# An AdaLN-LoRA expert layer on one core: where the weighted lora sums and the token stacks are transposed

### What does this kernel compute?

```python
y = x @ Wc.T + bias_c + scale[id][:, None, None] * ((x @ A[id].T) @ B[id].T)
logits = y @ gate_w.T
weights, selected = top_k(logits, 2)
w_full = sum(one_hot(selected, 8) * softmax(weights)[..., None], axis=2)
low = einsum("bsd,erd->ebsr", y, lora_A)
out = x + y @ base_w.T + base_b + 2.0 * einsum("ebsr,eor,bse->bso", low, lora_B, w_full)
```

### What does the change do?

- VectorE transposes the weighted lora sums: per tile sixteen 32 x 32 blocks from `lw` into `lw_t` in SBUF. TensorE's two transposes per batch into a bank and the reads of that bank are gone.
- One TensorE transpose per batch takes both token stacks, in product A behind j = 1; both direct stack products follow behind j = 3, and ScalarE copies the stack once. The orders on ScalarE and VectorE around them are changed accordingly.
- In all batches but the first and the last, the first x quadrant of the next batch is split between the two weighted sums.
- SyncE stores only the rows of P from 16 on, and waits for these stores ahead of the loads that read them instead of ahead of the loop.
- In the last batch, product D comes behind all expert products but the last piece of tile 0; that piece is finished and stored in two halves, the last by ScalarE's queue.
- GpSimd clears the warm-up operand, which has 256 columns; there are 14 warm-up matmuls instead of 7.

```diff
-WARM_UP = 7
+WARM_UP = 14
-        warm = shared("warm", [P, 512], F32R)
+        warm = shared("warm", [P, 2 * P], F32R)
+        lw_t = sb("lw_t", [P, 2, P], F32)
...
+        cut = OUTS[2][0] + HALF // 2
+        LAST = [(0, 0, OUTS[1][1], 2), (1, 0, OUTS[1][1], 4), (1, OUTS[2][0], D, 5), (0, OUTS[2][0], cut, 6), (0, cut, D, 7)]
+        def store_piece(engine, n):
+            h, lo, hi, finals = LAST[n]
+            engine.wait_ge(s_free, STAGE_A + FINALS * (B - 1) + finals)
+            engine.dma_start(out[TILES - TPB + h, :, lo:hi], o_sb[:, h, lo:hi]).then_inc(s_store[h], 16)
...
             for part in (HI, LO):
-                sp.dma_start(p_dram[part, :, 0:W], as_f32(p_hl[:, part, :])).then_inc(s_pst, 16)
-                sp.dma_start(p_dram[part, :, W:CW], as_f32(p_hl[:, part, 0:DIRECT])).then_inc(s_pst, 16)
-            sp.wait_ge(s_pst, 64)
+                sp.dma_start(p_dram[part, R:P, 0:W], as_f32(p_hl[R:P, part, :])).then_inc(s_pst, 16)
+                sp.dma_start(p_dram[part, R:P, W:CW], as_f32(p_hl[R:P, part, 0:DIRECT])).then_inc(s_pst, 16)
...
                 sp.wait_ge(s_cfree, b + 1)
+                sp.wait_ge(s_pst, 64)
...
-            for n, (h, piece) in enumerate([(h, piece) for h in range(2) for piece in range(NB)]):
-                lo, hi = OUTS[piece]
-                sp.wait_ge(s_free, STAGE_A + FINALS * (B - 1) + n + 1)
-                sp.dma_start(out[TILES - TPB + h, :, lo:hi], o_sb[:, h, lo:hi]).then_inc(s_store[h], 16)
+            for n in range(len(LAST) - 1):
+                store_piece(sp, n)
...
+            pool.memset(as_f32(warm[:]), 1.0).then_inc(s_warm, 1)
...
-            def stack_copy(b, h):
-                act.wait_ge(s_tr, TPB * b + h + 1)
-                rows = slice(APART * h, STACK)
-                act.activation(stack[rows, :], ps[T_BANK][rows, 0:P], ACT.Copy).then_inc(s_stack, 1)
+            def stack_copy(b):
+                act.wait_ge(s_tr, b + 1)
+                act.activation(stack[:], ps[T_BANK][0:STACK, 0:P], ACT.Copy).then_inc(s_stack, 1)
...
-                split_high(act, lw_hl[:, h, HI, :], ps[W_BANK][:, 0:P]).then_inc(s_lwh, 1)
+                split_high(act, lw_hl[:, h, HI, :], lw_t[:, h, :]).then_inc(s_lwh, 1)
...
                 sum_high(b, S3, raw_s3, 2)
+                if first:
+                    token_stack_high(b, 1)
                 sum_high(b, S2, raw_s2, 3)
-                stack_copy(b, 0)
-                token_stack_high(b, 1)
                 sum_high(b, S4, raw_s4, 4)
+                if first:
+                    stack_copy(b)
+                else:
+                    token_stack_high(b, 1)
                 sum_high(b, S1, raw_s1, 4)
-                stack_copy(b, 1)
+                if not first:
+                    stack_copy(b)
...
                 weighted_high(b, 0)
+                between = not (first or last)
+                if between:
+                    next_quadrant_high(b, 0)
                 weighted_high(b, 1)
...
+            store_piece(act, len(LAST) - 1)
...
-            dve.memset(as_f32(warm[:]), 1.0).then_inc(s_warm, 1)
...
+            def transpose_weighted(b, h):
+                dve.wait_ge(s_lw, TPB * b + h + 1)
+                for i in range(0, P, 32):
+                    for c in range(0, P, 32):
+                        ins = dve.transpose(out=lw_t[c:c + 32, h, i:i + 32], in_=lw[i:i + 32, h, c:c + 32])
+                ins.then_inc(s_lwt, 1)
...
-                if not first:
-                    token_stack_low(b, 0)
+                token_stack_low(b, 1 if first else 0)
                 x_low(b, 4, S3, raw_s3)
                 x_low(b, 5, S2, raw_s2)
-                token_stack_low(b, 1)
                 x_low(b, 6, S4, raw_s4)
+                if not first:
+                    token_stack_low(b, 1)
                 x_low(b, 7, S1, raw_s1)
...
                 dve.tensor_tensor(o[1][2], half_sums(BANK_C), o[1][2], ALU.add).then_inc(s_acc, 1)
-                weighted_low(b, 0)
+                transpose_weighted(b, 0)
                 dve.wait_ge(s_acc, 6 * b + 2)
                 dve.tensor_tensor(o[0][2], o[0][2], u2[:], ALU.add).then_inc(s_acc, 1)
                 dve.tensor_tensor(o[1][1], o[1][1], u2[:], ALU.add).then_inc(s_acc, 1)
+                weighted_low(b, 0)
                 dve.wait_ge(s_prod, PRODS * b + 4)
                 dve.wait_ge(s_acc, 6 * b + 3)
                 dve.tensor_tensor(o[1][2], half_sums(BANK_D), o[1][2], ALU.add).then_inc(s_acc, 1)
+                transpose_weighted(b, 1)
+                between = not (first or last)
+                if between:
+                    x_low(b + 1, 0, *QUADRANTS[0])
                 weighted_low(b, 1)
...
+                if last:
+                    halves = [(o_sb[:, 0, lo:hi], ps[BANK_D][:, lo - OUTS[2][0]:hi - OUTS[2][0]])
+                              for _, lo, hi, _ in LAST[3:]]
+                    finals = finals[0:2] + finals[3:] + halves
...
-                pe.matmul(ps[W_BANK][:], warm[:, 0:P], warm[:], start=(n == 0), stop=(n == WARM_UP - 1))
+                pe.matmul(ps[W_BANK][:, 0:2 * P], warm[:, 0:P], warm[:], start=(n == 0), stop=(n == WARM_UP - 1))
...
-                ins = direct(b, 1, (A21, A22), between=[(3, lambda: transpose_stack(0))])
-                ins.then_inc(s_first, 1)
-                product(BANK_A, A11, B11, True,
-                        between=[(0, lambda: direct_stack_product(0)), (2, lambda: transpose_stack(1))])
+                direct(b, 1, (A21, A22)).then_inc(s_first, 1)
+                product(BANK_A, A11, B11, True, between=[(1, transpose_stacks), (3, direct_stack_products)])
...
-                product(BANK_B, S2, T2, True, between=[(0, lambda: direct_stack_product(1))])
+                product(BANK_B, S2, T2, True)
...
-                product(BANK_D, S1, T1, True, between=[(1, lambda: transpose_weighted(0))])
+                product(BANK_D, S1, T1, True)
                 pe.wait_ge(s_u1, b + 1)
-                product(BANK_A, A12, B21, False, between=[(3, lambda: transpose_weighted(1))])
+                product(BANK_A, A12, B21, False)
...
-                product(BANK_D, S4, B22, False)
+                if not last:
+                    product(BANK_D, S4, B22, False)
                 pe.wait_ge(s_lwl, TPB * b + 2)
...
-                    expert_products(h, [(2, half_sums(second_half))])
+                    if not (last and h == 0):
+                        expert_products(h, [(2, half_sums(second_half))])
+                if last:
+                    product(BANK_D, S4, B22, False)
+                    expert_products(0, [(2, half_sums(BANK_D))])
```

More of the change, by code:

```diff
@@ L152, in adaln_ffn @@
         lw = sb("lw", [P, 2, ER], F32)
-        sb("pad1", [P, 2 * KT * HALF - 3 * 2 * HT * P - 3 * D - 7 * P], F32)
+        lw_t = sb("lw_t", [P, 2, P], F32)
+        sb("pad1", [P, 2 * KT * HALF - 3 * 2 * HT * P - 3 * D - 9 * P], F32)
         wfb[0] = shared("wf0", [P, 2, KT, DIRECT], F32R)
@@ L403, in _ @@
                     load_residual(TPB * b + TPB + h, h)
-            for n, (h, piece) in enumerate([(h, piece) for h in range(2) for piece in range(NB)]):
-                lo, hi = OUTS[piece]
-                sp.wait_ge(s_free, STAGE_A + FINALS * (B - 1) + n + 1)
-                sp.dma_start(out[TILES - TPB + h, :, lo:hi], o_sb[:, h, lo:hi]).then_inc(s_store[h], 16)
+            for n in range(len(LAST) - 1):
+                store_piece(sp, n)
             for h in range(2):
-                sp.wait_ge(s_store[h], 16 * (B - 1 + NB))
+                sp.wait_ge(s_store[h], 16 * (B - 1 + sum(piece[0] == h for piece in LAST)))
         @block.gpsimd
@@ L577, in weighted_high, with next_quadrant_high @@
                 act.wait_ge(s_lwt, TPB * b + h + 1)
-                split_high(act, lw_hl[:, h, HI, :], ps[W_BANK][:, 0:P]).then_inc(s_lwh, 1)
+                split_high(act, lw_hl[:, h, HI, :], lw_t[:, h, :]).then_inc(s_lwh, 1)
+            def next_quadrant_high(b, n):
+                if n % 2 == 0:
+                    act.wait_ge(s_x[n // 2], 16 * b + 32)
+                act.wait_ge(s_prod, PRODS * b + (1, 5, 5, 6)[n])
+                x_quadrant_high(*QUADRANTS[n])
             def batch(b, first=False, last=False):
@@ L599, in batch @@
                 if not last:
[L600 to L605, removed]
+                    for n in range(between, 4):
+                        next_quadrant_high(b, n)
             act.wait_ge(s_tl, 4 * HT)
@@ L773, in weighted_low @@
                 dve.wait_ge(s_lwh, TPB * b + h + 1)
-                split_low(dve, lw_hl[:, h, LO, :], ps[W_BANK][:, 0:P], lw_hl[:, h, HI, :]).then_inc(s_lwl, 1)
+                split_low(dve, lw_hl[:, h, LO, :], lw_t[:, h, :], lw_hl[:, h, HI, :]).then_inc(s_lwl, 1)
+            def transpose_weighted(b, h):
[4 more added lines that the diff above has]
+                ins.then_inc(s_lwt, 1)
             o = [[o_sb[:, h, slice(*OUTS[n])] for n in range(NB)] for h in range(2)]
@@ L821, in batch @@
```

(29 more changed lines are left out.)

### What does the profiler show before the change?

How to read it: one execution, slowest core, us unless ns; L and a number is a source line. 1 busy time by engine, 2 the same in 40 slices (tenths; PEclk the granted TensorE clock), 3 DMA queues, 4 the chain that set the end, 5 groups by cost and what they waited for, 6 DMA issues and landing times.

```text
span 348.4 us, 5895 instructions
## 1 busy us (share of the span) xinstructions
PE 342.5 (98%) x1941; PEld 310.2 (89%) x1941; DVE 248.8 (71%) x638; ACT 101.8 (29%) x234; POOL 19.5 (6%) x38
## 2 busy tenths in 40 slices
PE   8999999999999999999999999999999999999995
PEld 7999999999999998889899899889889989989984
DVE  5681399976286799488687767867857957868743
ACT  5670452312322840431212303204023123121200
POOL 4000000010004000201001001001000000100000
PEclk9999999999999999999999999999999999999999
DMA  7961311121010256564065056037117316306103
GB/s 216 326 247 63 90 32 60 62 68 55 5 60 2 72 154 234 179 224 146 23 219 178 0 183 237 0 115 242 64 51 248 120 51 243 125 26 215 53 0 120
DMA packets 18583, 41.91 MB, mean 120 GB/s; under 512 B 3111, under 2 KB 9865, under 8 KB 18572
## 3 DMA queue, kind: packets, MB, share of 16 engines
q1 hardware_dynamic: 18428, 41.70, 35.4%
q10 hardware_dynamic: 144, 0.07, 0.1%
HBM read 31.48 MB, written 10.87 MB: 122 GB/s over the span
## 4 chain that ended last, share of the span: by engine, by line
PE 87%; DMA 5%; DVE 4%; SPq 2%; issue 1%; ACT 0%; DVEq 0%
PE ps L923 36%; PE ps L876 20%; PE ps L864 11%; PE ps L913 10%; PE ps L941 6%; DMA p_dram<-p_hl 3%; DMA x_raw<-xT 2%; DVE g_late L297 1%; PE ps L934 1%; DVE o_sb L832 1%; SPq L380 1%; PE ps L845 1%; PE ps L955 0%; PE ps L962 0%; DVE c_st L297 0%
## 5 line engine op out<-in xcount | busy, mean ns | idle before, releaser
L876 PE MATMUL ps<-wf,wc_hl 128*128 128x460 f32 (+1 forms) x432 | 76.4, 338 | 0.0
L876 PEld LDWEIGHTS ps<-wf,wc_hl 128*128 128x128 f32 x432 | 70.2, 188 | 5.9
L923 PE MATMUL ps<-g_pair,xs 128*128 128x460 f32 x288 | 66.6, 374 | 0.0
L923 PEld LDWEIGHTS ps<-g_pair,xs 128*128 128x128 f32 x288 | 51.7, 188 | 5.5
L913 PE MATMUL ps<-gd,xs 128*128 128x256 f32 x384 | 48.1, 283 | 0.2 <-DVE o_sb L832 0.2
L913 PEld LDWEIGHTS ps<-gd,xs 128*128 128x128 f32 x384 | 47.2, 189 | 0.9 <-DVE xs L297 0.6
L923 PE MATMUL ps<-g_pair,xs_s 128*128 128x460 f32 x192 | 45.7, 375 | 0.0
L923 PEld LDWEIGHTS ps<-g_pair,xs_s 128*128 128x128 f32 x192 | 34.9, 188 | 5.9 <-issue 2.5
L832 DVE TENSOR_TENSOR o_sb<-ps,o_sb 128x460 f32<-128x460 f32 (+1 forms) x48 | 23.4, 512 | 22.7 <-PE ps L941 22.4
L864 PE MATMUL ps<-wf,wc_hl 128*128 128x460 f32 (+1 forms) x216 | 38.7, 341 | 0.0
L864 PEld LDWEIGHTS ps<-wf,wc_hl 128*128 128x128 f32 x216 | 35.5, 191 | 3.4 <-ACT wf L294 0.4
(11 more groups left out here) (93 smaller groups left out, 333.6 us busy)
## 6 DMA issues: line engine op xcount, KB each, us to landing
x_raw<-xT SPq DMA_DIRECT2D x16, 512.0 KB, 3.3
o_sb<-xr SPq DMA_DIRECT2D x16, 512.0 KB, 4.1
out<-o_sb SPq DMA_DIRECT2D x14, 512.0 KB, 2.7
wf_raw<-wf SPq DMA_DIRECT2D x6, 580.0 KB, 6.1
c_st<-p_dram SPq DMA_DIRECT2D x42, 72.5 KB
wc_raw<-wc SPq DMA_DIRECT2D x5, 512.0 KB, 3.2
p_dram<-p_hl SPq DMA_DIRECT2D x2, 580.0 KB, 8.2
wf_raw<-wc SPq DMA_DIRECT2D x8, 128.0 KB, 3.7
```

What stands on the lines that cost most here:

```text
L876: ins = pe.matmul(ps[NB * odd + b][:, 0:width(b)], wc_hl[odd][:, a, k * P:(k + 1) * P], wfb[b][:, m, k, :], start=(k == 0 and i == 0), sto ...
L923: ins = pe.matmul(half_sums(bank), tokens(kind, a)[:, j * P:(j + 1) * P], operand(weight, j, m), start=(start and j == 0 and n == 0), stop ...
```

### What were the times without the change?

| | before |
|---|---|
| time, median of 3 runs | 349.08 us (349.02 to 350.06) |
| profiled execution: its own time, its span | 350.17 us, 348.4 us |
| TensorE matmul, busy | 342.5 us (98%) |
| VectorE, busy | 248.8 us (71%) |
| ScalarE, busy | 101.8 us (29%) |
| GpSimd, busy | 19.5 us (6%) |
| mean granted TensorE clock | 0.998 |
| TensorE's waits: for the warm-up operand, for s_tok, for o_sb | 1.4, 0.6, 0.2 us |
| chain that ended last: TensorE, DMA, VectorE | 87%, 5%, 4% |

### What was expected?

The prediction took TensorE, busy 98% of the span, as the bound. Its terms, -2.0 - 0.75 - 0.2 + 0.7 + 0.3, summed to about -2 us: 347.1 us, range 345.4 to 350.0.

### Did it help?

The kernel now needs 7.7% more time.

The changed kernel takes 376.31 us (median of 6 runs, 374.10 to 377.12), the kernel before 349.00 us in the same comparison: the ratio is 1.0767, 95% interval 1.0749 to 1.0786. The change makes the kernel 7.7% slower.

A forecast was written before the change was run, and what follows sets the result against it.

The forecast's parts named there:

- the price of a block: VectorE's 32 x 32 block transposes, 32 a batch: estimated at 0.10 us each, 1.6 us for each half.
- the mis-sized term: VectorE's added block transposes, 1.6 us a tile: last combining addition just fits; allowed 0.1 us a batch, 0.7 in all.
- The rival: VectorE's block transposes at 0.15 us each: TensorE waits in every batch, time about 352 us; chance of slower 0.16.
- The saving of 0.8 us at the last store: End of the last batch: the smaller last store gives back about 0.8 us.
- TensorE's removed work: Two lora transposes and one token-stack transpose leave every batch: 0.28 us each batch, 2.0 us over seven.
- The 0.75 us that TensorE waited at the start of the second batch: Start of the second batch: SyncE's later wait loads x some 10 us earlier and ends this 0.75 us wait.
- The 0.2 us of the warm-up: Warm-up ahead of the first batch: the changed warm-up may give 0.2 us.

### Why was the prediction wrong?

**The main cause.** The loss of 27 us is due to VectorE's sixteen block transposes per tile. They take 3.43 us a tile, 6.9 us a batch, and end too late for TensorE, which waits 21.2 us in all, ahead of the half-stack matmuls and of the expert products, and runs part of the work behind these waits at the lower clock. With nothing but these transposes put back on TensorE the changed kernel took 349.2 us instead of 376.3; with them alone added to the kernel before, it took 368.4 instead of 349.5.

**The step that failed: the price of a block.** The prediction put a block transpose at 0.10 us, between an 8-column operation (0.08 us from start to start) and a 128-column one (0.28 us busy), and so 1.6 us a tile. Measured are (3.43 - 0.20)/15 = 0.215 us from start to start and 3.43 us a tile, 1.8 us more than forecast. That the width in columns allows 0.10 us was right: four transposes of 32 columns over all 128 partitions start 0.104 us apart. But all rows that it drew on were operations on all 128 partitions. Here each operation writes another group of 32 partitions than the one before, and it starts only about when that one has ended. With each block written to the group that it came from, which leaves out the moving of the blocks and changes the group only every fourth time, the sixteen took 1.97 us: the instructions ended 0.09 to 0.10 us apart inside a group and 0.21 us where it changed. Copies of the moved blocks, without any turning, took 2.95 us.

The Trainium skill has this rule on its page "VectorE: DVE Perf Modes", in the section "Two Vector instructions with no wait between them": an instruction whose output starts in another group of 32 partitions than the last output, or whose input does than the last input, is held until all earlier VectorE instructions have finished. The trace agrees for the output: 0.215 us with the group changing each time, 0.104 us where it doesn't. No run here changes the group that is read alone. By that rule the blocks of a 128 x 128 transpose are held in any order, as either the group that is read or the group that is written must change at every step.

**What the mis-sized term did.** The prediction followed VectorE's last combining addition to its deadline, the half-stack matmuls, and said that at 1.6 us a tile it just fits. That reading held: at 1.97 us a tile batches 1 to 6 had no wait. At 3.43 us the addition ends 22.5 us into the batch instead of the forecast 21.0 (an end near 309.9, less the batch's start at 288.90 in the trace before), and TensorE waits 1.3 to 1.5 us there. The difference is less than 1.8 us, as the chain ahead of the transposes came 0.4 us later instead of 0.8. The second tile's transposes, behind that addition, make a second wait of 0.9 us ahead of the expert products in five of these six batches; for them the prediction had no term in any batch but the last. Batches 1 to 6 so grew by 13.0 us.

**The rival was the right one, at too low a price.** The prediction named a block price of 0.15 us as the strongest way to be slower, with 352 us. It counted a later addition and a longer last batch; at 0.215 us the second wait in five of batches 1 to 6, one of 2.6 us in batch 0 and the clock come on top.

**The last batch.** Forecast was 0.3 us worse, from a wait of 1.4 us ahead of the expert products, which were moved ahead of product D. It got 7.7 us longer: TensorE waits there 3.3 us with nothing to do, and at half its clock the next fifteen expert products take 5.10 us, against 2.80 at the full one, and product D 3.54 against 2.68. With the old order of the last batch alone put back the kernel took 371.0 us, 5.3 us less. The price of a block is not all of this. At 1.97 us a tile the wait was 1.64 us, near the forecast, yet the last batch took 35.05 us instead of 31.67: the fifteen products behind the wait took 4.40 us, with a clock of 0.57 in the mean of 4 us. The lower clock behind the wait is a second term, which the prediction put at nothing. The saving of 0.8 us at the last store can't be seen: with one wide transpose per tile, which leaves out the moving of the blocks, the last batch still takes 31.6 us, as before.

**The gains.** TensorE's removed work was forecast at 0.28 us a batch, 0.11 for each lora transpose and 0.06 for a token-stack transpose; without waits a batch takes 27.50 us instead of 27.84, so 0.34. All of this is the two lora transposes, 0.17 us each: with them back on TensorE, batches take 27.84 us, so the one token-stack transpose for two gains nothing that shows. The 0.75 us that TensorE waited at the start of the second batch is in no list of waits of the changed kernel, nor of that with the wide transposes, where batch 0 has no other wait; this was forecast of SyncE's later wait, which was not tried alone. The 0.2 us of the warm-up did not show: in the seven traces with the new warm-up the first batch starts at 120.4 to 121.1 us, in the two with the old one at 120.3 and 120.8. With the wide transposes the kernel takes 346.5 us, near the 347.1 forecast, but this does not bear the forecast out: that kernel spends 0.30 us a tile and not 1.6, and leaves out the moving of the blocks. The kernel that came nearest to the forecast price, with 1.97 us a tile, took 351.3 us, 4.2 above the forecast, with its waits in batch 0 and in the last batch and the lower clock behind the latter.

### What carries over to other kernels?

Price a small operation from rows with the same partitions and the same change of partition group, not only the same columns, before multiplying it by 32: here a factor of two in one operation turned a forecast gain of 0.6% into a loss of 7.7%. An engine that is busy 71% of the span can still be the one that is late: follow its chain to the deadline, and note how much it may slip before the limiting engine stands still. A transpose that the limiting engine does in passing (here about 0.17 us each: 27.84 - 27.50 us a batch for two) is cheaper than one that holds up the engine feeding it.

The Trainium skill's page "VectorE: DVE Perf Modes", section "Rules for kernel authors", advises TensorE for a 128 x 128 transpose if the result may go to PSUM. The runs agree, with 349.2 us for TensorE's transposes against 376.3 us for VectorE's.

### What did the runs show of the hardware?

- The price of a VectorE instruction depends on the one before it. Start to start, on 32 columns, in the mean: 0.104 us for transposes over all 128 partitions; for blocks of 32 partitions that change the written partition group each time 0.185 us as copies and 0.215 us as transposes.
- One VectorE instruction over 128 x 128 turns all sixteen 32 x 32 blocks where they stand in 0.30 us, and the next operation starts 0.23 us behind its start.
- TensorE's clock fell behind some of the waits: with TensorE busy 0.69 of 4.70 us in the last batch, then half the clock (0.50, 1.2 GHz); 3.39 of 6.50 us in batch 0, then 0.61 in the mean of the next 2.5 us; 2.48 of 4.00 us in batch 3, then 0.60 in the mean of the next 4 us. But with 2.50 of 4.00 us in batch 5 it stayed at 1.00, and so it did in batch 3 of the kernel with the old order of the last batch, which waits nearly as long there (1.35 us instead of 1.52). What decides between the two was not shown. With product D put into the wait of the last batch it stayed at 1.00.
- A wait can so cost more than its length: in the last batch 3.3 us of waiting brought 3.2 us of slower matmuls behind it (5.10 - 2.80 and 3.54 - 2.68), and with the block price at 1.97 us a tile 1.64 us of waiting brought 1.6 us (4.40 - 2.80).
